# Attention maxima on two halves of TensorE's rows, with the operand stacks written fully repeated to DRAM by SyncE

**Profile.** One profiled execution on the slowest core, in us unless ns is written; L12 is line 12 of the kernel. 1 busy time (PEld: TensorE's weight loads), 2 busy tenths in 40 slices (PEclk: granted clock), 3 DMA queues, 4 the chain that ended last, 5 costly groups with the idle time before them and its releaser, 6 DMA issues.

```text
span 1518.2 us, 33893 instructions
## 1 busy us (share of the span) xinstructions
PE 1190.1 (78%) x14742; PEld 745.9 (49%) x14742; DVE 789.8 (52%) x1653; ACT 502.1 (33%) x829; POOL 316.2 (21%) x403
## 2 busy tenths in 40 slices
PE   7778998999999999979456154755577559999991
PEld 5544322332323246645234143644455449999991
DVE  2155886797999203313887987366545601121212
ACT  2213776676777831123343011211111211111110
POOL 3535110465511121100211002022200220000004
PEclk9888999999999999979755555555556769999996
DMA  9972004004000020010000000000000189888853
GB/s 318 164 92 101 16 26 61 23 23 63 25 26 20 32 92 1 0 45 1 0 2 2 0 2 2 4 5 5 5 5 5 40 298 370 292 316 291 317 200 114
DMA packets 68709, 129.23 MB, mean 85 GB/s; under 512 B 9234, under 2 KB 47698, under 8 KB 62674
## 3 DMA queue, kind: packets, MB, share of 16 engines
q1 hardware_dynamic: 64930, 115.14, 26.0%
q0 software_dynamic: 3632, 11.93, 2.3%
HBM read 107.60 MB, written 19.40 MB: 84 GB/s over the span
## 4 chain that ended last, share of the span: by engine, by line
PE 64%; DVE 16%; issue 7%; DMA 5%; ACT 4%; POOL 3%; SPq 0%; POOLq 0%; DVEq 0%; ACTq 0%
PE ps L1463 11%; PE ps L1076 7%; PE ps L1148 7%; PE ps L1135 6%; PE ps L1474 5%; PE ps L1239 4%; PE ps L1202 4%; PE ps L1213 4%; DVE arena L1684 3%; PE ps L1088 2%; PE ps L1362 2%; PE ps L1394 2%; DVE arena L1686 2%; DMA av_dram<-arena 2%; DVE arena L1524 1%
## 5 line engine op out<-in xcount | busy, mean ns | idle before, releaser
L1524 DVE TENSOR_REDUCE arena<-ps 128x1 f32<-128x512 f32 x512 | 322.8, 683 | 81.1 <-PE ps L1076 79.8
L864 ACT ACTIVATE arena<-ps 128x1024 f32<-128x1024 f32 x256 | 248.1, 1021 | 89.8 <-PE ps L1135 89.6
L1076 PE MATMUL ps<-arena 96*128 96x512 bf16 x512 | 184.3, 390 | 19.8 <-DMA arena<-qk_parts 10.0
L1463 PE MATMUL ps<-arena 128*128 128x128 f32 x1472 | 170.7, 277 | 1.9 <-issue 1.4
L1463 PEld LDWEIGHTS ps<-arena 128*128 128x128 f32 x1472 | 170.2, 194 | 3.8 <-issue 1.8
L1135 PE MATMUL ps<-arena 98*128 98x512 bf16 x512 | 153.8, 384 | 1.8 <-ACT arena L864 1.4
L1148 PE MATMUL ps<-arena 128*32 128x512 f32 x1024 | 139.0, 615 | 0.6 <-ACT arena L864 0.6
L1855 DVE TENSOR_TENSOR arena<-ps,arena 128x256 f32<-128x256 f32 x92 | 39.1, 425 | 165.4 <-ACT arena L1006 165.4
L1076 PEld LDWEIGHTS ps<-arena 96*128 96x128 bf16 x512 | 42.8, 97 | 162.6 <-DVE arena L1524 116.7
L1006 ACT ACTIVATE arena<-ps 128x256 f32<-128x256 f32 x92 | 35.3, 384 | 207.9 <-PE ps L1463 207.9
L611 POOL TENSOR_TENSOR rstd<-var_eps,minus_half 128x1 f32<-128x1 f32 x64 | 38.6, 604 | 269.4 <-DVE var_eps L1509 269.1
(11 more groups left out here) (230 smaller groups left out, 1649.2 us busy)
## 6 DMA issues: line engine op xcount, KB each, us to landing
arena<-in_ew SPq DMA_DIRECT2D x23, 2048.0 KB, 8.2
arena<-in_ew SPq DMA_DIRECT2D x23, 1024.0 KB, 10.7
arena<-in_x_t SPq DMA_DIRECT2D x4, 2048.0 KB, 21.8
arena<-qk_parts SPq DMA_DIRECT2D x24, 256.0 KB, 10.0
qk_parts<-arena POOLq DMA_DIRECT2D x12, 384.0 KB, 6.6
av_dram<-arena SPq DMA_DIRECT2D x16, 256.0 KB, 2.0
arena<-qk_parts SPq DMA_DIRECT2D x6, 512.0 KB, 18.1
xs_dram<-arena POOLq DMA_DIRECT2D x1, 2944.0 KB, 11.8
```

The source lines that it names most:

```text
L864: act.activation(prob[:, n % 2, 2 * g:2 * g + 2, :], ps[:, 2 * g:2 * g + 2, :], ACT.Exp, scale=DH ** -0.5).then_inc(exp_out, 1)
L1076: pe.matmul(ps[:, bank, :], qstk[0:NPART, b % 2, h, qt * P:(qt + 1) * P], kstk[0:NPART, h, half * S:(half + 1) * S], start=True, stop=True ...
L1463: mm = pe.matmul(ps[:, m, (2 * half + i) * ET:(2 * half + i + 1) * ET], ew1[:, slot, c, col:col + P], xst[:, t % 2, c, :], start=(c == 0), ...
L1524: dve.tensor_reduce(mxq[:, m % 2, half, qt, h % 4:h % 4 + 1], ps[:, bank, :], AX.X, ALU.max).then_inc(max_out, 1)
```

**Starting point.**

| | before |
|---|---|
| median of 3 runs | 1515.07 us |
| profiled execution: own time / span | 1520.0 / 1518.2 us |
| PE, VectorE, ScalarE, GpSimd busy over the span | 78%, 52%, 33%, 21% |
| 0 to 147 us (loads, projections, mixing, 48 maxima): PE, VectorE busy | 114.45, 57.02 us; DMA 164 GB/s |
| 147 to 502 us (loop with maxima): PE, VectorE, ScalarE busy | 345.79, 297.43, 242.49 us |
| 502 to 530 us (last 12 units): PE, ScalarE busy | 26.59, 24.84 us |
| 530 to 1518 us (FFN, second layer): PE, VectorE busy | 703.30, 432.00 us |

**Computes.**

```python
h = einsum('bhid,oi,od->bho', x, tok_weighted_sum, tok_weight)          # "mix"
n = layernorm(h)
q = relu(n @ Wq.T + bq); k = relu(keys @ Wk.T + bk); v = relu(values @ Wv.T + bv)
score = einsum('bhsd,bhtd->bhst', heads(q), heads(k)) / sqrt(16)         # 4 x 16 heads, 512 x 1024
a = einsum('bhst,bhtd->bhsd', softmax(score), heads(v))
h = h + rearranged(a) + n
h = h + ffn(layernorm(h))                                                # binarized weights
h = h + delta_rule_attention(layernorm(h))
h = h + mixture_of_experts(layernorm(h))                                 # 8 experts, top 1
```

**Patch.** A maximum now uses 64 rows of the stacks, four pairs of parts, in place of 96: heads 0 to 7 have their stack on partitions 0 to 95 and heads 8 to 15 theirs turned around, so that two successive maxima use partitions 0 to 63 and 64 to 127. The scores of a quad take two heads of each kind; those of the second kind use all 128 rows, of which 30 are zero. The heads of a quad and the order of the maxima change accordingly, and a unit's matmuls are ordered two maxima, scores, two maxima, sums. In DRAM every part is written once for each place that it has in the stack (`k_rows`, `q_rows`: 72 transfers on SyncE's queue in place of 12 on GpSimd's), each part as soon as it is made, and a stack is read with 3 transfers in place of 6. The third load of x comes behind the keys' stack. The first layer norm's tiles are normalized by VectorE in place of GpSimd; the attention output is added a batch at a time in place of half a batch, and the statistics after it are taken four tiles at a time. ScalarE's work stays, its steps on the key units in the order of the query units.

```diff
-        qk_parts = nc.dram_tensor("qk_parts", [3, D, NK + B * S], BF16, kind="Internal").ap()
+        k_rows = nc.dram_tensor("k_rows", [2, 6, DH, 8, NK], BF16, kind="Internal").ap()
+        q_rows = nc.dram_tensor("q_rows", [B, 2, 6, DH, 8, S], BF16, kind="Internal").ap()
...
-            head, qt, half = k // 8, k % 8 // 2, k % 2
-            return head // NH, head % NH, qt, half
+            m, c, qt, half = k // 32, 2 * (k % 2) + k % 32 // 16, k % 16 // 4, k % 4 // 2
+            return m, c, qt, half
+
+        def head_of(m, c):
+            return 2 * (m % 4) + c % 2 + 8 * (c // 2)
+
+        K_BLOCKS = ((0, 2, 5), (1, 3), (4,))
+        Q_BLOCKS = ((0, 1, 4), (2, 3), (5,))
+
+        def part_rows(u, t, n):
+
+            i, m = divmod(u, 2)
+            if u < 4:
+                rows = k_rows[m, K_BLOCKS[t][n], :, :, S * i:S * i + S]
+            else:
+                rows = q_rows[i - 2, m, Q_BLOCKS[t][n]]
+            return rows.rearrange("d h n -> h d n")
...
+            sp.wait_ge(wtok_ok, 1)
+            for r, h in ((NPART, 0), (32, 8)):
+                sp.dma_start(kstk[r:r + 2, h:h + 8].rearrange("p h (a n) -> p (h a) n", a=2),
+                             mrow[0:2, 0].unsqueeze(1).broadcast_to([2, NH, S])).then_inc(d_load["q"], 16)
             load_x(1)
+
+            def store_parts(u):
+
+                part = part_k[:, u] if u < 4 else part_q[:, u % 2]
+                for t, made in enumerate((pj_out, pj_mid, pj_split)):
+                    sp.wait_ge(made, u + 1)
+                    for n in range(3 - t):
+                        sp.dma_start(part_rows(u, t, n), part[:, t]).then_inc(d_kpart if u < 4 else d_qpart[u % 2], 16)
+
+            for u in range(4):
+                store_parts(u)
+            def load_stack(dst, src, done):
+                rows = src.rearrange("p t d h n -> p (t d) (h n)")
+                for par, r, n, at_row in ((0, 0, 96, 0), (1, 0, 64, 64), (1, 64, 32, 0)):
+                    sp.dma_start(dst[at_row:at_row + n, 8 * par:8 * par + 8].rearrange("p h n -> p (h n)"), rows[par, r:r + n]).then_inc(done, 16)
+
+            sp.wait_ge(d_kpart, 384)
+            load_stack(kstk, k_rows, d_kstk)
             load_x(2)
 
-            order_k, order_q = (0, 1, 0, 1, 2, 0), (0, 0, 1, 1, 0, 2)
-            sp.wait_ge(d_kpart, 64)
-            for r, t in enumerate(order_k):
-                sp.dma_start(kstk[r * DH:(r + 1) * DH], qk_parts[t, :, 0:NK].rearrange("(h d) n -> d h n", d=DH)).then_inc(d_kstk, 16)
-            sp.wait_ge(mm_tok, 4)
-            load_x(3)
-
             def load_queries(b):
-                for r, t in enumerate(order_q):
-                    sp.dma_start(qstk[r * DH:(r + 1) * DH, b % 2],
-                                 qk_parts[t, :, NK + b * S:NK + (b + 1) * S].rearrange("(h d) n -> d h n", d=DH)
-                                 ).then_inc(d_qstk[b], 16)
+                for m in range(2):
+                    sp.wait_ge(d_qpart[m], 96 * (b + 1))
+                load_stack(qstk[:, b % 2], q_rows[b], d_qstk[b])
 
             sp.wait_ge(v_mm, KC)
             for b in range(2):
-                for m in range(2):
-                    sp.wait_ge(d_qpart[m], 16 * (b + 1))
+                store_parts(4 + 2 * b)
+                store_parts(5 + 2 * b)
                 load_queries(b)
+                if b == 0:
+                    sp.wait_ge(mm_tok, 4)
+                    load_x(3)
+            store_parts(8)
+            store_parts(9)
...
+            store_parts(10)
+            store_parts(11)
...
-                if j in (4, 8):
-                    b = j // 4 + 1
-                    sp.wait_ge(st_mm, 16 * j)
-                    for m in range(2):
-                        sp.wait_ge(d_qpart[m], 16 * (b + 1))
-                    load_queries(b)
                 if j:
                     move_quad(j - 1)
+                if j in (4, 8):
+                    sp.wait_ge(st_mm, 16 * j)
+                    load_queries(j // 4 + 1)
...
-            def normal_tile(stage, j, done):
-
-                rstd_of(stage, j)
-                pool.wait_ge(ln_rstd, stage * NT + j + 1)
-                pool.tensor_scalar(xn[:, j, :], h_res[:, j, :], mv[:, j, 0:1], rstd[:, j:j + 1], ALU.subtract, ALU.mult).then_inc(done, 1)
+            def normal_tile(j):
+
+                rstd_of(1, j)
+                pool.wait_ge(ln_rstd, NT + j + 1)
+                pool.tensor_scalar(xn[:, j, :], h_res[:, j, :], mv[:, j, 0:1], rstd[:, j:j + 1], ALU.subtract, ALU.mult).then_inc(ln1_out, 1)
...
-                pool.wait_ge(pj_split, u + 1)
-                m = u % 2
-                cols = (u // 2) * S
-                pool.dma_start(qk_parts[:, m * P:(m + 1) * P, cols:cols + S].rearrange("t p n -> p t n"),
-                               split_of(u)).then_inc(d_kpart if u < 4 else d_qpart[m], 16)
-
-            def split_queries(b):
-                take_first(4 + 2 * b)
-                take_first(5 + 2 * b)
-                take_second(4 + 2 * b)
-                take_second(5 + 2 * b)
+
+            def split_pair(u):
+                take_first(u)
+                take_first(u + 1)
+                take_second(u)
+                take_second(u + 1)
...
-            def add_pair(i):
-
-                pool.wait_ge(d_attc, 32 * (i + 1))
-                pool.wait_ge(d_rden, 32 * (i + 1))
-                pstep(pool.tensor_tensor(attc[:, i % 2], attc[:, i % 2], rden[:, i % 2], ALU.mult))
-                row = h_res[:, 2 * i:2 * i + 2, :].rearrange("p f (s u) -> p f u s", u=2)
-                pool.tensor_tensor(row, attc[:, i % 2].rearrange("p (f u s) -> p f u s", f=2, u=2), row, ALU.add).then_inc(at_add, 1)
...
+            def add_batch(b):
+
+                pool.wait_ge(d_attc, 128 * (b + 1))
+                pool.wait_ge(d_rden, 128 * (b + 1))
+                for f in range(2):
+                    pstep(pool.tensor_tensor(attc[:, f], attc[:, f], rden[:, f], ALU.mult))
+                    row = h_res[:, 4 * b + 2 * f:4 * b + 2 * f + 2, :].rearrange("p f (s u) -> p f u s", u=2)
+                    pool.tensor_tensor(row, attc[:, f].rearrange("p (f u s) -> p f u s", f=2, u=2), row, ALU.add).then_inc(at_add, 1)
...
-                b, h, qt, half = max_of(k)
+                m, c, qt, half = max_of(k)
+                h, b, rows = head_of(m, c), m // 4, slice(64 * (c // 2), 64 * (c // 2) + 64)
                 if k % 128 == 0:
-                    pe.wait_ge(d_qstk[b], 96)
+                    pe.wait_ge(d_qstk[b], 48)
                 if k < LEAD:
...
-                pe.matmul(ps[:, bank, :], qstk[0:NPART, b % 2, h, qt * P:(qt + 1) * P], kstk[0:NPART, h, half * S:(half + 1) * S],
+                pe.matmul(ps[:, bank, :], qstk[rows, b % 2, h, qt * P:(qt + 1) * P], kstk[rows, h, half * S:(half + 1) * S],
                           start=True, stop=True).then_inc(sm_mm, 1)
...
-                    h = 4 * (m % 4) + 2 * g + i
-                    mm = pe.matmul(ps[:, 2 * g + i, :], kstk[0:NROW, h, kc * P:(kc + 1) * P], qstk[0:NROW, m // 4 % 2, h, :],
+                    h, rows = head_of(m, 2 * g + i), slice(0, P if g else NROW)
+                    mm = pe.matmul(ps[:, 2 * g + i, :], kstk[rows, h, kc * P:(kc + 1) * P], qstk[rows, m // 4 % 2, h, :],
                                    start=True, stop=True)
...
-                for i, k in enumerate(ks[:2]):
+                for k in ks[:2]:
                     maximum(k)
-                    scores(n, i)
-                if not ks:
-                    scores(n, 0)
-                    scores(n, 1)
-                for k in ks[2:3]:
+                scores(n, 0)
+                scores(n, 1)
+                for k in ks[2:]:
                     maximum(k)
                 if n:
                     attend(n - 1)
-                for k in ks[3:]:
-                    maximum(k)
...
+            for j in range(4):
                 dve.wait_ge(tok_out, j + 1)
                 ln_stats(j)
+                if j:
+                    ln_apply(0, j - 1)
+            dve.wait_ge(d_load["v"], 48)
+            for kc in range(KC):
+                value_tile(kc)
+                if kc == 1:
+                    ln_apply(0, 3)
+            dve.wait_ge(d_kpart, 384)
+            dve.memset(qstk[32:64, :, 8:NH], 0.0)
+            for j in range(4, 9):
+                dve.wait_ge(tok_out, j + 1)
+                ln_stats(j)
+                ln_apply(0, j)
+            for j in range(9, NT):
+                for i, k in enumerate(range(7 * (j - 9), min(7 * (j - 8), LEAD))):
+                    reduce_max(k)
+                    if i == 2 and j > 9:
+                        ln_apply(0, j - 1)
+                dve.wait_ge(tok_out, j + 1)
+                ln_stats(j)
+            ln_apply(0, NT - 1)
...
-                if n % KC == 3 and n >= KC:
+                if n % KC == 5 and n >= KC:
                     invert_sums(n // KC - 1)
-                if n >= 24 and n % 16 in (8, 9):
```

(11 more changed lines are left out.)

**After the run.** Slower: a run takes 4.0% more time than it did.

| | before | after |
|---|---|---|
| median of 4 runs | 1516.27 us | 1582.23 us (1569.76 to 1594.51) |
| ratio to before, 95% interval | | 1.0403 [1.0322, 1.0484] |
| profiled execution: span | 1518.2 us | 1568.0 us |
| first maximum starts | 87.5 us | 84.2 us |
| first scores start | 141.4 us | 154.2 us |

The change made the kernel 4% slower. One of the four runs after it (1594.51 us) was in a slower state; the ratio compares the other three, whose median is 1576.31 us, 60 us above the one before. The profiled execution after was the fastest of its four, so the trace shows 49.8 us of these 60 us: 12.8 more until the first scores, 41.0 more from there to the last maximum (402.1 against 361.1), 2.0 more until the FFN and 6.0 less behind it (977 to 986 us in all the traces of this study).

What follows compares the result with a forecast made beforehand. The prediction took PE to set the loop's pace before the change, closely followed by VectorE, and VectorE to bound it after. Its sum was 1515 - 30 - 3 + 2 = 1484 us, range 1463 to 1507.

Steps and rivals of the forecast that it cites:

- The term in front of the loop: Before the attention loop: doubled block writes on SyncE, long-row stack reads and normalizing on VectorE together gain 3 us.
- the danger I named: Slower case, before the loop: SyncE's 72 in-order block writes bring stacks 12 us later; with no overlap 1527 us; slower 0.05.
- The overlap itself: Attention loop: a pair's two maxima on different row halves overlap, cutting PE's unit by 2 x 0.27 us to about 2.3.
- VectorE as the next limit: Attention loop: VectorE then bounds it, 2.51 us busy a unit, estimated 2.80 on average with statistics, reciprocals and imperfect handovers.
- The part of the loop that I forecast: Attention loop: units fall from 3.06 to 2.80 us on average, times 116 units, 30 us gained.
- The 2 us counted for the end of attention: End of attention: adding a whole batch and taking four tiles' statistics costs about 2 us unhidden by the FFN's first matmuls.

**Why the prediction was wrong.**

**The main cause: the maxima of the next quad came too late, because SyncE takes its orders in sequence.** The forecast of 1484 us has no term for SyncE's part in the loop; it counts the reciprocals among VectorE's work only. The change moves the reciprocals of a finished quad's sums (a quad: four heads, eight units of the loop) on VectorE from the fourth to the sixth unit of the next quad. SyncE waits for them, stores and spreads them, and only then stores the maxima of the quad after it and reads them back. PE needs those two units (5.2 us) later, and the chain takes 8.6 us. PE then waited 57.1 us in 14 places, none before the change. With SyncE storing the maxima before it waits for the reciprocals, and loading the next queries' stack after both, the waits were gone and the kernel took 1509.2 us in place of 1576.3 (the median of the three runs that the ratio compares). With the reciprocals alone back in the fourth unit it took 1530.7 us, and the same move of the reciprocals alone in the old kernel took that one from 1514.5 to 1547.5 us. At two of the 14 places (22.7 us) the load of the next queries' stack stood in between as well, which the change had also put behind the moves of the finished quad; 11.0 us stayed there with the reciprocals moved back. What the load's place costs by itself was not tested. The prediction asks only whether VectorE has room for the reciprocals, not who waits for VectorE's result and what stands behind that waiter.

**The wait cost more than its length.** At the first of these places PE stood still for 3.5 us; the granted clock then fell from 1.00 to 0.50, the lower of its two levels (four score matmuls in 1.80 us against 0.97). From the first scores to the last maximum the mean granted clock fell from 0.98 to 0.92. So the overlap of the maxima, which takes work off PE, shortened its busy time there from 349.75 to 341.10 us only; with the late maxima cured it was 324.2 us at a clock of 0.97. The lower clock cost some 17 us on top of the 57.1 us of waits.

**The term in front of the loop had the wrong sign: 3 us gained were forecast, 12.8 were lost.** The transfers went as I thought: the first maximum came at 84.2 us in place of 87.5, so SyncE's block writes did not delay it against the old kernel, and the danger I named, stacks 12 us late, did not come about. But between the mixing's 128-row matmuls a 64-row maximum has no partner to overlap with, and going from 128 rows to 64 and back costs time: 0.95 us for a maximum and two mixing matmuls in place of 0.65, 48 times. A 96-row maximum at the same place costs nothing of the kind, so it is not any difference in height. With these 48 maxima at 96 or 128 rows the first scores came at 137.1 us in place of 154.2. In the trace after the change the weights of the 128-row matmul begin to load 0.31 us after the 64-row matmul ahead of them has begun; before, they began together with the 96-row one. Why the load waits is not shown. The Trainium skill (TensorE: Matmul & The Clock Gate, Part 3: Packing small matmuls) says that matmuls on different strips of the array's rows run at once, and that a weight load runs beside matmuls in flight only when the row group differs (another sentence there also allows for a background weight buffer). The traces agree with the first, 0.32 us for a pair on different halves against 0.54 on the same half, and disagree with the second as it stands: in the kernel before, 128-row weights were loaded beside a 96-row matmul on the same rows (both from 100.67 us).

**The overlap itself was right, its size on PE was not.** I counted 2 x 0.27 us less per unit, 2.3 us for PE, and VectorE as the next limit. A unit came to 2.61 us: a pair takes 0.32 us, not 0.27, and four scores behind it 0.97, where two pairs of 0.43 did before. The second pair of the old unit, between the scores, had cost only 0.43 us and not 0.54. So 0.23 us of the 0.54 came; that the change between 64 and 128 rows takes the rest, as in front of the loop, is likely and not shown by a run of its own. PE's chain has no gap in such a unit, but VectorE is level with it: with the late maxima cured, 26 reductions in a row took 16.96 us, 2.61 for four, where four took 2.39 at their fastest in the old kernel. That the overlap is what helps is shown by pairs put on the same half: 3.04 us a unit and 1552.8 us, against 2.61 and 1509.2; set against the old kernel's runs taken beside each, the overlap is worth some 39 us.

**The part of the loop that I forecast was there underneath.** With the late maxima cured, the stretch from the first scores to the last maximum took 340.9 us against 361.1 before, 20 us less where I forecast 30. Three waits, 13.9 us in all, are left in it: TensorE's transposing of the maxima waits for GpSimd, where the maxima's step stands behind the FFN's weights. With both losses cured the kernel took 1495.3 us, 1.5% under the old one. The 2 us counted for the end of attention were measured as 2.0 after the change, and as 1.1 with the late maxima cured.

What stays open: how much SyncE's issue of the block writes, now in the chain in front of the first maximum, could give if another engine issued a part; that was not tried.

**What to carry to other kernels.**

When a change moves a small step on one engine, follow its result to the engine that waits for it, and read what that engine has queued behind the wait: here a reciprocal of 0.24 us, two units later, held up an unrelated transfer that TensorE needs. Order a queue's waits by when their results are needed, not by which work they belong to. And put half-height matmuls beside each other in pairs: in this kernel a pair on two halves paid, a pair on one half did not, and a single one among full-height ones cost 0.30 us.

**What the hardware showed that I had not expected.**

Two 64-row bf16 matmuls of 512 columns took 0.32 us together on different halves, 0.54 on the same half; a single one among 128-row float32 matmuls cost 0.30 us more than a 96-row one. A store of 8 KB landed in 1.3 us with nothing ahead of it, in 3.9 us behind two spreads of 64 KB each, and in 9.7 us behind the 1.5 MB of a queries' stack (twice; PE waited 10.6 and 12.1 us there).
